# Linear attention by half chunks: a state after every 64 tokens, and all small products in quarters of TensorE

## The diff under test

A chunk's recurrence is cut in two halves of 64 tokens. Keys times values are made for each half by itself, and VectorE makes two states from them: a middle one (after the first 64 tokens) and the next chunk's. Outputs take the queries of the first half against the state before the chunk and those of the second half against the middle state, so that scores are needed within a half only. The score, masked and state products become products of 64 rows by 64 columns, one to each quarter of TensorE's array; for that, odd heads hold the tokens of the two halves swapped (the normalised input is stored with its first 64 tokens repeated, and the weights of keys and values are grouped by even and odd heads). State products come ahead of the scores of the same chunk, instead of after its outputs. The PSUM banks are dealt out anew. The core of the diff:

```diff
-    HW = DH + 2
+    HW = DH + 1
...
-            ahh = [sb(s, f"ahh{h}", [P, TILE // 2], F32R) for h in range(2)]
-            ahl = [sb(s, f"ahl{h}", [P, TILE // 2], F32R) for h in range(2)]
-            ahf = sb(s, "ahf", [P, TILE // 2])
+            ahh = [sb(s, f"ahh{h}", [P, 2, P + DH], F32R) for h in range(2)]
+            ahl = [sb(s, f"ahl{h}", [P, 2, P + DH], F32R) for h in range(2)]
+            ahf = sb(s, "ahf", [P, 2, P + DH])
...
+            am = sb(s, "am", [P, 2, PR, DH])
+            state = [sb(s, f"state{k}", [P, PR, HW]) for k in range(2)]
+            middle = sb(s, "middle", [P, PR, HW])
...
-        OB = (6, 2)
+        OB = (2, 4)
+        RING = (0, 1, 6, 7)
...
+            def turn():
+
+                turns.append(RING[len(turns) % len(RING)])
+                return turns[-1]
...
+            def scores(banks, n):
+                for bank, m in zip(banks, "ab"):
+                    job(bank, f"S{n}{m}", "dve", f"am{n}{m}")
+
+            def state_products(n):
+                last = n % CB == CB - 1
                 for j in range(2):
-                    for g in ("a", "b"):
-                        pe.append(f"S{n}{g}{j}")
-                        jobs.append((f"S{n}{g}{j}", 2 + 2 * j + (g == "b"), "dve", f"am{n}{g}{j}"))
-                        dve.append(f"am{n}{g}{j}")
+                    pe.append(f"D{n}.{j}")
+                    jobs.append((f"D{n}.{j}", OB[j], "dve", f"sm{n}.{j}"))
+                    if not last:
+                        jobs.append((f"D{n}.{j}'", OB[j] + 1, "dve", f"ss{n}.{j}"))
+                for name in ("sm",) if last else ("sm", "ss"):
+                    dve.extend(f"{name}{n}.{j}" for j in range(2))
+                dve.extend(f"am{n}{m}" for m in "ab")
...
+                half, own = (n // 2) % 2, slice(h * DH, h * DH + P)
+                lh, ll = ahh[half][:, n % 2, own], ahl[half][:, n % 2, own]
...
             def scores(n):
 
-                half, own = n // 2, slice((n % 2) * P, (n % 2 + 1) * P)
+                half, first = (n // 2) % 2, (n % 2) * P
+                banks = [bank(f"S{n}{m}") for m in "ab"]
                 for j in range(2):
-                    queries_made = [(X["dve"], f"phi_Q{half}.{2 * j + 1}", 0)] if n % 2 == 0 else []
-                    emptied((f"S{n}a{j}", f"S{n}b{j}"), (X["act"], f"kf{n}.{j}", 0), *queries_made)
-                    ba, bb = (ps[X["banks"].bank[f"S{n}{g}{j}"]] for g in "ab")
-                    for k in range(4):
-                        p, cols = 4 * j + k, slice(k * P, (k + 1) * P)
-                        ia = nc.tensor.matmul(ba[:, cols], kf[0:DH, p, :], qf[half % 2][0:DH, p, own], start=True, stop=True)
-                        ib = nc.tensor.matmul(bb[:, cols], kf[DH:P, p, :], qf[half % 2][DH:P, p, own], start=True, stop=True)
-                    ia.then_inc(*X["pe"].step(f"S{n}a{j}"))
-                    ib.then_inc(*X["pe"].step(f"S{n}b{j}"))
-
-            halves = [(half, slice(half * DH, (half + 1) * DH)) for half in range(2)]
+                    after("act", f"kf{n}.{j}")
+                    if n % 2 == 0:
+                        after("dve", f"phi_Q{n // 2}.{2 * j + 1}")
+                    for p in range(j * HP, (j + 1) * HP):
+                        for m, rows in halves:
+                            for at, place in halves:
+                                tok = first + (at ^ m) * DH
+                                ins = nc.tensor.matmul(banks[m][place, p * DH:(p + 1) * DH], kf[rows, p, place],
+                                                       qf[half][rows, p, tok:tok + DH], start=True, stop=True)
+                            if p == PR - 1:
+                                ins.then_inc(*X["pe"].step(f"S{n}{'ab'[m]}"))
 
             def outputs(g):
 
@@ -829,32 +877,41 @@
                 place = [slice((p % HP) * HW, (p % HP + 1) * HW) for p in range(PR)]
                 banks = [[ps[OB[j] + m] for m in range(2)] for j in range(2)]
                 for j in range(2):
-                    emptied([f"O{g}.{j}{m}" for m in "ab"], *([(X["dve"], f"sd{g - 1}.1", 0)] if old else []))
-                    for p in range(j * HP, (j + 1) * HP) if old else ():
-                        for half, tok in halves:
+                    emptied([f"O{g}.{j}{m}" for m in "ab"], (X["dve"], f"sm{g}.{j}", 0))
+                    for p in range(j * HP, (j + 1) * HP):
+                        for half, tok in halves if old else halves[1:]:
                             for m, rows in halves:
                                 first = k * P + half * DH
-                                nc.tensor.matmul(banks[j][m][tok, place[p]], qf[(g // 2) % 2][rows, p, first:first + DH], state[rows, p, :],
-                                                 start=(p == j * HP), stop=False, skip_group_check=True)
+                                ins = nc.tensor.matmul(banks[j][m][tok, place[p]], qf[(g // 2) % 2][rows, p, first:first + DH],
+                                                       (middle if half else state[k])[rows, p, :],
+                                                       start=(p == j * HP), stop=False, skip_group_check=True)
+                    ins.then_inc(*X["pe"].step(f"I{g}.{j}"))
+                after("dve", f"am{g}b")
                 for j in range(2):
 
-                    after("dve", f"am{g}b{j}")
+                    after("pe", f"I{g}.{j}")
                     for p in range(j * HP, (j + 1) * HP):
                         for m in range(2):
                             for half, tok in halves:
-                                ins = nc.tensor.matmul(banks[j][m][tok, place[p]], am[:, 2 * j + m, p % 4, tok], vt[k][:, 2 * p + m, :],
-                                                       start=(not old and p == j * HP), stop=True, skip_group_check=True)
+                                rows = halves[half ^ m][1]
+                                ins = nc.tensor.matmul(banks[j][m][tok, place[p]], am[rows, m, p, :], vt[k][rows, 2 * p + m, :],
+                                                       start=(half == 0 and not old and p == j * HP), stop=True, skip_group_check=True)
                     ins.then_inc(*X["pe"].step(f"O{g}.{j}"))
 
-            def state_products(g):
+            def state_products(n):
+
+                both = n % CB < CB - 1
+                after("act", f"v{n}.1")
                 for j in range(2):
-                    b = bank(f"D{g}.{j}")
+                    banks = [bank(f"D{n}.{j}{x}") for x in ("", "'")[:1 + both]]
                     for p in range(j * HP, (j + 1) * HP):
                         cols = slice((p - j * HP) * HW, (p - j * HP + 1) * HW)
-                        for m, rows in halves:
-                            ins = nc.tensor.matmul(b[rows, cols], kt_[g % 2][:, p * P + m * DH:p * P + (m + 1) * DH],
-                                                   vt[g % 2][:, 2 * p + m, :], start=True, stop=True)
-                    ins.then_inc(*X["pe"].step(f"D{g}.{j}"))
+                        for half in range(1 + both):
+                            for m, place in halves:
+                                rows = halves[half ^ m][1]
+                                ins = nc.tensor.matmul(banks[half][place, cols], kt_[n % 2][rows, p * P + m * DH:p * P + (m + 1) * DH],
+                                                       vt[n % 2][rows, 2 * p + m, :], start=True, stop=True)
+                    ins.then_inc(*X["pe"].step(f"D{n}.{j}"))
...
                 transposed_keys(0)
+                state_products(0)
                 scores(0)
...
                     outputs(g)
-                    if old < CB - 1:
-                        state_products(g)
...
                     transposed_outputs(g)
                     if n + 1 == NC:
                         f_norm(1)
                     if more:
+                        state_products(n)
                         scores(n)
...
+                for first, width in ((0, P), (P, DH)):
+                    ins = nc.scalar.activation(ahf[:, :, first:first + width], src[:, :, 0:width], ACT.Identity,
+                                               scale=affine[:, 0:1], bias=affine[:, 1:2])
+                ins.then_inc(*X["act"].step(f"hf{hh}"))
...
             def masked(n):
-                for j in range(2):
-                    for g in ("a", "b"):
-                        after("pe", f"S{n}{g}{j}")
-                        nc.vector.tensor_tensor(am[:, 2 * j + (g == "b"), :, :],
-                                                ps[X["banks"].bank[f"S{n}{g}{j}"]][:, :].rearrange("p (h n) -> p h n", n=P),
-                                                mask[:, :, :], ALU.mult).then_inc(*X["dve"].step(f"am{n}{g}{j}"))
+                for m, g in enumerate("ab"):
+                    after("pe", f"S{n}{g}")
+                    nc.vector.tensor_tensor(am[:, m, :, :], ps[X["banks"].bank[f"S{n}{g}"]][:, :].rearrange("p (h n) -> p h n", n=DH),
```

(186 more changed lines are left out.)

27 lines of the change are left out of this document (9 added, 18 removed).

## The computation

```python
Q = phi((x @ Wq).reshape(b, t, H, DH))        # phi(x) = elu(x) + 1
K = phi((x @ Wk).reshape(b, t, H, DH))
V = (x @ Wv).reshape(b, t, H, DV)
KV = jnp.einsum('bhti,bhtj->bhtij', K, V)
S = jnp.cumsum(KV, axis=2)                    # over the tokens of a sequence
z = jnp.cumsum(K, axis=2)
num = jnp.einsum('bhti,bhtij->bhtj', Q, S)
den = jnp.maximum(jnp.einsum('bhti,bhti->bht', Q, z), EPS_DEN)[..., None]
out = (num / den).transpose(0, 2, 1, 3).reshape(b, t, H * DV)
return out @ Wo
```

## Baseline

| | |
|---|---|
| median of 3 executions | 894.17 us (893.96 to 896.34) |
| profiled execution | 894.49 us, span 892.8 us |
| TensorE (PE) busy | 846.1 us, 95% of the span |
| VectorE (DVE) busy | 578.5 us, 65% |
| ScalarE (ACT) busy | 558.6 us, 63% |
| GpSimd (POOL) busy | 364.0 us, 41% |
| granted TensorE clock | 0.995 of full speed |

### Profiler output for the unedited kernel

One profiled execution on the slowest core, in us unless ns is written; L12 is line 12 of the kernel. 1 busy time (PEld: TensorE's weight loads), 2 busy tenths in 40 slices (PEclk: granted clock), 3 DMA queues, 4 the chain that ended last, 5 costly groups with the idle time before them and its releaser, 6 DMA issues.

```text
span 892.8 us, 22545 instructions
## 1 busy us (share of the span) xinstructions
PE 846.1 (95%) x9282; PEld 723.7 (81%) x9282; DVE 578.5 (65%) x1292; ACT 558.6 (63%) x1008; POOL 364.0 (41%) x290
## 2 busy tenths in 40 slices
PE   0899999999999999999999999999889799999997
PEld 0688888768988899888998889898778578887886
DVE  8657383566868768687686876867697763718120
ACT  3778778576455454555545555455566567777774
POOL 4698988680101001010010100100156668879784
PEclk9999999999999999999999999999999999999999
DMA  7002020201001010010000100201004320101010
GB/s 247 1 24 72 24 72 0 83 1 49 14 3 39 13 34 18 2 37 15 25 26 3 38 14 27 60 3 38 26 25 120 95 70 24 48 24 48 1 48 25
DMA packets 56744, 34.26 MB, mean 38 GB/s; under 512 B 1984, under 2 KB 55232, under 8 KB 56640
## 3 DMA queue, kind: packets, MB, share of 16 engines
q1 hardware_dynamic: 56640, 32.79, 12.6%
HBM read 22.29 MB, written 10.49 MB: 37 GB/s over the span
## 4 chain that ended last, share of the span: by engine, by line
PE 77%; ACT 10%; DVE 6%; issue 3%; POOL 2%; DMA 1%; SPq 0%; ACTq 0%; DVEq 0%; POOLq 0%
PE ps L629 33%; PE ps L777 19%; PE ps L845 7%; PE ps L600 6%; PE ps L837 3%; PE ps L691 3%; PE ps L855 3%; DVE ol L1498 3%; PE ps L818 3%; ACT ee L1105 2%; ACT kf L1132 2%; ACT vt L1124 1%; ACT oh L1172 1%; ACT rr L1106 1%; ACT junk L1032 1%
## 5 line engine op out<-in xcount | busy, mean ns | idle before, releaser
L1105 ACT ACTIVATE ee<-ps 128x512 f32<-128x512 f32 x128 | 77.6, 606 | 136.9 <-PE ps L777 131.4
L1710 POOL TENSOR_TENSOR axs<-ay,axr 128x512 f32<-128x512 f32 x8 | 10.2, 1277 | 301.8 <-DVE ay L1509 301.8
L1593 POOL TENSOR_TENSOR alA<-full,ahA 128x512 fp32r<-128x512 f32 x74 | 100.0, 1364 | 41.8 <-DVE ahA L1269 34.8
L1261 DVE SCALAR_TENSOR_TENSOR full<-ps,sc,gate 128x512 f32<-128x512 f32 x64 | 46.6, 747 | 107.0 <-PE ps L629 67.7
L629 PE MATMUL ps<-ahA,wh 128*128 128x512 f32 x288 | 113.7, 395 | 1.2 <-POOL alA L1593 1.2
L629 PE MATMUL ps<-ahB,wh 128*128 128x512 f32 x288 | 113.5, 394 | 0.2 <-POOL alB L1593 0.2
L629 PE MATMUL ps<-alA,wh 128*128 128x512 f32 x288 | 112.4, 390 | 0.0
L629 PE MATMUL ps<-alB,wh 128*128 128x512 f32 x288 | 112.4, 390 | 0.0
L1593 POOL TENSOR_TENSOR alB<-full,ahB 128x512 fp32r<-128x512 f32 x76 | 98.8, 1313 | 13.9 <-ACT ahB L1013 8.0
L1468 DVE TENSOR_TENSOR am<-ps,mask 128x512 f32<-128x512 f32 x128 | 79.2, 682 | 2.1 <-PE ps L819 2.0
L1012 ACT ACTIVATE full<-ps,sc 128x512 f32<-128x512 f32 x86 | 59.5, 691 | 33.5 <-PE ps L629 23.2
(11 more groups left out here) (178 smaller groups left out, 2251.7 us busy)
## 6 DMA issues: line engine op xcount, KB each, us to landing
wst<-in_ternary SPq DMA_DIRECT2D x5, 512.0 KB, 8.0
stage<-in_attn SPq DMA_DIRECT2D x4, 512.0 KB, 4.6
xlnA<-x_scratch SPq DMA_DIRECT2D x8, 256.0 KB, 2.8
axr<-x_scratch SPq DMA_DIRECT2D x8, 256.0 KB, 4.7
yx_scratch<-ay SPq DMA_DIRECT2D x8, 256.0 KB, 2.3
xs_scratch<-axs SPq DMA_DIRECT2D x8, 256.0 KB, 2.4
xlnA<-yx_scratch SPq DMA_DIRECT2D x8, 256.0 KB, 2.8
xlnB<-yx_scratch SPq DMA_DIRECT2D x8, 256.0 KB, 3.3
```

The lines of the kernel that those rows point to most:

```text
L1105: nc.scalar.activation(ee[k][:, :], src[:, :], ACT.Exp).then_inc(*X["act"].step(f"e_{name}"))
L1593: return nc.gpsimd.tensor_tensor(dst, src, hi.bitcast(F32), ALU.subtract)
```

## Measured

New time over old: 0.9641, so faster.

| | before | after |
|---|---|---|
| median | 894.07 us | 862.46 us (861.18 to 863.09) |
| ratio | 1 | 0.9641 (95% interval 0.962 to 0.9663) |
| span of the profiled execution | 892.8 us | 861.4 us |
| first to last block of masked products | 212.7 to 651.1, 438.4 us | 215.8 to 620.1, 404.3 us |
| TensorE records in the profile (matmul) | 9282 | 11458 |

The kernel became 3.6% faster, by 31.6 us, where 51 were forecast; 862.46 lies just outside the range of 834 to 860. The gain is all in the attention: 34.1 us between the first and the last block of masked products.

What follows compares the result with a forecast made beforehand. The prediction took TensorE's own work to bound the attention stage. From 894 us it took 56 us net for shorter products and added 5 us of VectorE waits: 843 us, range 834 to 860.

Steps and rivals of the forecast that it cites:

- the pace of the old quarter products: Attention products: all four kinds become quarters of 64 records at about 1.1 us; scores save 32 us, masked products 28.
- a net gain of 56 us: Attention: 32 us from scores and 28 from masked products, state products nothing, 4 us back in first and last chunks.
- half a block, in the first and last chunk of a sequence, at 0.55 us: First and last chunk of four sequences: half a set of products more, 4 x 2 x 0.55 = 4 us back.
- The rival: Fresh-weight quarters keep 32 ns a record: scores gain nothing, state products cost 1 us more in 28 chunks; 925 us; slower 0.04.
- 5 us for waits on VectorE at the masked block: Masked block: VectorE needs 2.76 us instead of 2.48 before it, so waits of some tenths in part of the chunks.
- The step that failed: Attention, 260 to 560 us: TensorE busy 298.87 of 300 us, so its own work sets the time unless other engines delay it.

## Afterwards

### Why the prediction was wrong

**Main cause of the outcome.** The change gained 31.6 us (894.07 to 862.46) because the score, masked and state products run as quarters of TensorE's array at about 16 ns a record (one fp32 product stands in the trace as two weight loads and two matmuls; a record here is one of the matmuls). It gained no more because TensorE, its blocks now shorter, stood still, waiting for its next instructions, at places a multiple of 256 apart in its list. Such a stretch of 256 is called a page here. What is lost at the 77 page starts in the attention, each distance of starts less 0.05 us, sums to 18.7 us; before it was 0.6 us at 60 of them. The forecast was 843 us with a range of 834 to 860; the 18.7 us are almost all of the 19.5 between 843 and 862.46.

**What was right: the products.** The forecast took the pace of the old quarter products, 64 records in about 1.1 us, for all four kinds, and a net gain of 56 us. Without pauses the blocks measured 1.05 to 1.15 us for scores (2.11 before), 1.05 for masked products (1.92 before), 0.98 for state products (1.03 before for half as many), 0.99 for queries times state (1.10 before). Two errors cancelled, which was luck: the forecast left out the gain on queries times state, some 3 us, and put half a block, in the first and last chunk of a sequence, at 0.55 us, where the next block followed only after 0.84 to 0.87. Summed over the chunks, block by block, that is about 189 us before and 133 after, if pauses and waits are left out: about 56 us. Less the 18.7 us at page starts, 4.5 of waits for VectorE and 1.5 of a fall of the clock behind one pause, some 31 are left, and 31.6 were measured. This is an estimate: other waits between the first and the last masked block (3.5 us before, 2.1 after) are left out of it. The rival, quarters that keep 32 ns a record and a time of about 925 us, did not come true.

**Right in size, not in place: VectorE.** The forecast gave back 5 us for waits on VectorE at the masked block. There TensorE waited for it nowhere: the only waits of that block, 0.5 us in all, name no engine. It did wait 4.5 us in four places in the output projection, for the low parts of the outputs, so the size was luck. Three more waits that the profile puts down to VectorE (2.5 us) fall on page starts and are among the 18.7 us; about 1.1 us of these may have been VectorE's, since with VectorE lighter two of the three shrank by that. With state additions and masks cut to a fraction, the kernel took 856.78 us, 4 to 6 less.

**The step that failed** is the first one: "its own work sets the time, and other engines matter only if they begin to hold it up". It left out a third thing that TensorE needs, its instructions, and so put at nothing what measured 18.7 us. Two blocks of quarters one behind the other are 256 instructions (weight loads and matmuls) in 2 us. Where such a pair filled a page, the page was used up in 1.9 to 3.5 us. In the kernel after, a packet of 16 KB of the instruction queue mostly started 0.5 to 1.5 us after a page had been entered and took 0.88 to 1.47 us; behind each pause, TensorE went on 1.27 to 1.60 us after one had landed. Together that is about 3.5 us, an estimate, and no two packets in the attention started less than 3.27 us apart. Of the 11 pages there that were used up in under 3.3 us, 8 ended in a pause of 0.45 us or more; in two of the other three the packet had started before the page was entered. Before, a page lasted 7.5 us on average in the attention (60 packets between 205 and 655 us), and counted at the same number modulo 256 none was used up in under 4.7 us: the old kernel stayed clear of it, so no row of its profile showed a wait of this kind.

One run shows that this is the cause. With 128 satisfied waits put ahead in TensorE's list and the work unchanged, each of these pauses moved to another place, one into the middle of a projection that has no wait, always at the same number modulo 256; they still summed to 17.9 us. A second agrees: with four large products a chunk between state products and scores, some 38 us of work cost only 18 us (880.55 us in all). The loss at page starts fell to 7.2 us there, though the waits for VectorE also fell, from 4.5 to 0.2 us.

The Trainium skill says, in Runtime: NRT & Kernel Launch, section Instruction fetch mechanics, that instructions are refilled in 16 KiB blocks of 256, and that "The cost of crossing a 16 KiB boundary is one DMA tail-bump, mostly hidden." The trace agrees on the block (93 packets of 16 KB, pauses 256 apart). On the cost it differs for this kernel: at 63 of the 77 crossings in the attention TensorE went on within 0.45 us, but at 14 only after 0.48 to 2.1 us, and 18.7 us in all were not hidden.

**What stays open.** In four of the pauses, 6.9 of the 18.7 us (they ended 236.98, 263.96, 290.53 and 522.44 us from the start), the page had lasted 4.5 to 6.4 us, long enough by the sum above. But the packet for the next one started only 4.0 to 6.1 us after the page was entered; each followed one or two pages that had been used up in 1.9 to 3.8 us. No packet of the data queue started in the first 4 us of these pages, so the core's data transfers did not hold it up. With the large products put in, four of the six pauses left were of this kind, in pages of 7.6 us. Why the packet started so late no run here tells. Nor was a faster order of the blocks tried.

### What to carry to other kernels

Where many small products follow each other, count instructions as well as columns: divide a stretch into pages of 256 TensorE instructions, and ask of each whether the work in it lasts longer than the closest packets of the instruction queue in the trace (3.3 to 3.5 us here). A longer page is not yet safe: 4 of the 14 pauses here ended pages of 4.5 us and more. A wait named "issue" in the middle of a block, at places a multiple of 256 apart, is the sign; long products between two blocks of small ones give the page time to arrive (here 38 us of them cost 18). What a change of shape brings should be read from rows of the same shape: quarters at the pace of the old quarters came out to within some 3 us a kind.

### What the runs showed of the hardware

Records of the small products start in steps. In the old masked products (128 rows by 64 columns of weights) two start about every 0.058 us; of quarters (64 by 64) four do. Where only two of the four quarters have work, as in the first and last chunk of a sequence, two start every 0.058 us, so half a block takes 0.94 us from its first to its last record, and a whole one 0.95. That is the term of the forecast that put half a block at half the time.

A product of 64 rows by 128 columns of weights is no cheaper for a shorter moving side: two records start every 0.112 us, 56 ns a record, with 64 or 65 columns moved (in the kernel with half as many products, twice as wide) and with 128 moved (in the scores before). Quarters, with half the weights each, took 16 ns a record over a whole block, a factor of 3.5 for half the weights.

A pause may cost a second time. After the one of 2.1 us that ended at 382.79 us, the granted clock fell to its lower level, 1.2 GHz, for most of the next stretch (columns: length, busy time and count of TensorE, weight loads, VectorE, ScalarE, GpSimd, granted clock, DMA):

```profile
380.00:383.00 3.00, 1.12 (x72) 0.98 (x63) 2.36 (x6) 0.18 (x1) 0.00 (x0) 1.00 0.58 148
383.00:386.60 3.60, 3.60 (x42) 2.50 (x38) 3.27 (x13) 1.65 (x4) 0.66 (x1) 0.53 0.02 6
```

The six products of the next keys and the queries times state behind them took 4.1 us there, and 2.6 us elsewhere. That the pause is the cause is not shown. Behind the pauses of 1.8 to 2.0 us that ended at 236.98, 263.96 and 290.53 us the clock did not fall, and with half as many products, twice as wide, it fell at 319.2 us with no pause of 0.45 us in the 100 us before.
